# D x of a pair added by one 128x128 transpose, transposes in the odd steps, x products of 256 columns

## The diff under test

D x of a pair is added by one transpose of both `xd` tiles together, a matmul with `is_transpose` that starts the sum in PSUM, in place of two matmuls with the identity as the moving operand. The transposes of `xs` go from the step of lag 4 to that of lag 5, those of `yg` from 12 to 13, and the sums of squares from 16 to 17; so they stand in the odd steps, where the scan, the gate and the output projection are. The stages of VectorE and GpSimd that follow them move by one step too. The x products leave out the 4 columns of padding from tile 3 on: each of the three banks was written in full once, by tiles 0 to 2, and the padding columns stay.

```diff
-SPLIT_STEP, HOT_STEP = 5, 18
+SPLIT_STEP, HOT_STEP = 5, 19
...
+                first = 0 if n < 3 else PAD
                 for kt in range(KT):
                     ks = slice(kt * P, kt * P + P)
-                    ins = split_product(nc, x_bank[n % 3][:, 0:COLS], w_hi[:, n % HALVES, ks], w_lo[:, n % HALVES, ks],
-                                        K["x_hi"][:, kt, :], K["x_lo"][:, kt, :], kt == 0, kt == KT - 1)
+                    ins = split_product(nc, x_bank[n % 3][:, first:COLS], w_hi[:, n % HALVES, ks], w_lo[:, n % HALVES, ks],
+                                        K["x_hi"][:, kt, first:], K["x_lo"][:, kt, first:], kt == 0, kt == KT - 1)
...
                 rows = [slice(j * OWN, j * OWN + OWN) for j in range(2)]
-                for j in range(2):
-                    nc.tensor.matmul(bank_y[rows[j], pair * P:pair * P + P], xd[:, (2 * k + j) % XD_RING, :], K["ident"][:],
-                                     start=True, stop=False, skip_group_check=True)
+                skipped = xd[:, 2 * k % XD_RING:2 * k % XD_RING + 2, :].rearrange("p j t -> p (j t)")
+                nc.tensor.matmul(bank_y[:, pair * P:pair * P + P], skipped, K["ident"][:], start=True, stop=False,
+                                 is_transpose=True, skip_group_check=True)
...
-                if at(p, 4, 2) is not None:
-                    transpose_x(at(p, 4, 2))
-                if at(p, 12, QUAD) is not None:
-                    transpose_y(at(p, 12, QUAD))
-                if at(p, 16, PER_GROUP) is not None:
-                    sum_squares(at(p, 16, PER_GROUP))
+                if at(p, 5, 2) is not None:
+                    transpose_x(at(p, 5, 2))
+                if at(p, 13, QUAD) is not None:
+                    transpose_y(at(p, 13, QUAD))
+                if at(p, 17, PER_GROUP) is not None:
+                    sum_squares(at(p, 17, PER_GROUP))
...
-                if at(p, 5, 2) is not None:
-                    weigh(at(p, 5, 2))
-                if at(p, 13, QUAD) is not None:
-                    weigh_channels(at(p, 13, QUAD))
-                if at(p, 17, PER_GROUP) is not None:
-                    mean(at(p, 17, PER_GROUP))
+                if at(p, 6, 2) is not None:
+                    weigh(at(p, 6, 2))
+                if at(p, 14, QUAD) is not None:
+                    weigh_channels(at(p, 14, QUAD))
+                if at(p, 18, PER_GROUP) is not None:
+                    mean(at(p, 18, PER_GROUP))
...
-                if at(p, 17, PER_GROUP) is not None:
-                    root(at(p, 17, PER_GROUP))
+                if at(p, 18, PER_GROUP) is not None:
+                    root(at(p, 18, PER_GROUP))
```

## The program it belongs to

```python
proj = hidden_states @ in_proj_w.T                      # [S, 512] @ [512, 18560]
gate, xBC, dt = jnp.split(proj, [INTER, INTER + CONV_DIM], axis=-1)   # INTER = 8192 = 128 heads x 64
conv = depthwise causal convolution of xBC, 4 taps, plus conv_b
x, Bm, Cm = jnp.split(silu(conv), ...)
# chunked scan: scores = (C B^T) * exp(decays), Y = scores @ (x * dt) + carried states
Y = (Ydiag + Yoff).reshape(Bsz, S, H, P) + x * D[None, None, :, None]
yg = y * silu(gate)                                     # then RMS norm over groups of 1024 channels
out = (yg_g * rstd) * norm_w @ out_proj_w.T             # [S, 8192] @ [8192, 512]
```

## Where the time went without the edit

| what | value |
|---|---|
| time, median of 3 runs | 350.88 us (350.11 to 351.47) |
| profiled execution: its own time | 352.39 us |
| its span on the slowest core (core 7) | 350.6 us |
| spans of the eight cores | 342.7 to 350.6 us |
| TensorE matmuls busy | 317.0 us (90%) |
| TensorE weight loads busy | 245.2 us (70%) |
| VectorE busy | 270.0 us (77%) |
| ScalarE busy | 204.6 us (58%) |
| GpSimd busy | 155.9 us (44%) |
| HBM read | 70.79 MB, 203 GB/s over the span |

### Profiler output for the unedited kernel

The page is one execution under the profiler, slowest core; times in us unless marked ns, Lnnn a source line. Parts: engine busy times, 40 slices in busy tenths (PEclk is TensorE's granted clock), DMA queues, the critical chain, the costliest instruction groups (busy, mean ns, idle before and its releaser), DMA issues. The chain is left out here.

```text
span 350.6 us, 8156 instructions; the slowest of 8 cores (342.7 to 350.6 us)
## 1 busy us (share of the span) xinstructions
PE 317.0 (90%) x2803; PEld 245.2 (70%) x2803; DVE 270.0 (77%) x608; ACT 204.6 (58%) x548; POOL 155.9 (44%) x128
## 2 busy tenths in 40 slices
PE   1899999778799999999999999999999887979892
PEld 1899866667788887888878878888787424442440
DVE  4599799969998867879979978869869789742603
ACT  4655724567788877877986887877887100100000
POOL 0645321626458756656756754764764100000000
PEclk9999999899999999999999999999999999987987
DMA  7968899129989999999999899699799400000000
GB/s 213 326 228 250 277 277 248 40 59 227 316 175 229 249 272 304 323 240 305 326 290 321 265 334 286 224 301 271 227 274 291 172 0 1 2 0 0 2 0 15
DMA packets 27355, 71.54 MB, mean 204 GB/s; under 512 B 4418, under 2 KB 4550, under 8 KB 26672
## 3 DMA queue, kind: packets, MB, share of 16 engines
q1 hardware_dynamic: 27316, 71.03, 69.1%
HBM read 70.79 MB, written 0.23 MB: 203 GB/s over the span
## 5 line engine op out<-in xcount | busy, mean ns | idle before, releaser
L1499 POOL TENSOR_TENSOR w_lo<-raw_w,w_hi 128x512 fp32r<-128x512 f32 x61 | 78.5, 1287 | 74.1 <-ACT w_hi L1134 73.6
L135 DVE SCALAR_TENSOR_TENSOR v<-bank,first,v 128x256 f32<-128x256 f32 x192 | 91.7, 478 | 10.9 <-ACT v L1139 5.9
L128 PE MATMUL bank<-x_hi,w_hi 128*128 128x260 f32 x256 | 79.1, 309 | 6.7 <-DVE m_xs L1251 2.7
L130 PE MATMUL bank<-x_hi,w_lo 128*128 128x260 f32 x256 | 73.0, 285 | 0.0
L129 PE MATMUL bank<-x_lo,w_hi 128*128 128x260 f32 x256 | 72.7, 284 | 0.0
L128 PEld LDWEIGHTS bank<-x_hi,w_hi 128*128 128x128 f32 x256 | 48.5, 189 | 28.8 <-issue 17.5
L1139 ACT ACTIVATE v<-bank,first 128x256 f32<-128x256 f32 x62 | 34.7, 559 | 25.5 <-PE bank L130 25.4
L129 PEld LDWEIGHTS bank<-x_lo,w_hi 128*128 128x128 f32 x256 | 48.8, 191 | 0.0
L130 PEld LDWEIGHTS bank<-x_hi,w_lo 128*128 128x128 f32 x256 | 48.5, 190 | 0.0
L1134 ACT ACTIVATE w_hi<-raw_w 128x512 fp32r<-128x512 f32 x61 | 37.7, 618 | 0.0
L1159 ACT ACTIVATE m_e<-csb,k_tok 128x64 f32<-128x64 f32 x128 | 36.8, 337 | 0.3 <-PEq L197 0.3
(11 more groups left out here) (210 smaller groups left out, 618.0 us busy)
## 6 DMA issues: line engine op xcount, KB each, us to landing
raw_w<-in_w_main SPq DMA_DIRECT2D x64, 512.0 KB, 10.9
m_raw_o<-in_w_out SPq DMA_DIRECT2D x52, 256.0 KB, 10.8
raw_w<-in_w_pair SPq DMA_DIRECT2D x8, 512.0 KB, 10.3
csb<-cs_rows SPq DMA_DIRECT2D x16, 256.0 KB, 9.3
raw_w<-in_w_out SPq DMA_DIRECT2D x6, 512.0 KB, 12.8
m_w_dn<-in_q_dn SPq DMA_DIRECT2D x10, 256.0 KB, 12.4
q_gu<-in_q_gu SPq DMA_DIRECT2D x4, 344.0 KB, 10.3
p_wk<-in_wk_t SPq DMA_DIRECT2D x1, 1024.0 KB, 15.6
```

The costliest lines, as they stand in the source:

```text
L128: nc.tensor.matmul(out, w_hi, x_hi, start=first, stop=False)
L130: return nc.tensor.matmul(out, w_lo, x_hi, start=False, stop=last)
L135: return nc.vector.scalar_tensor_tensor(out=v[:, 0:n], in0=pre[:, PAD - lag:PAD - lag + n], scalar=conv_w[:, col, TAPS - 1 - lag:TAPS - la ...
L1499: nc.gpsimd.tensor_tensor(w_lo[:, n % HALVES, :], raw_w[:, slot(n), HID:], w_hi[:, n % HALVES, :].bitcast(F32), ALU.subtract).then_inc(S[" ...
```

## Timing with the edit

Run time went up by 3.6%.

The changed kernel takes 363.66 us (median of 4 runs, 362.84 to 367.07) where the kernel before took 351.18 us beside it; the ratio is 1.036 with an interval of 1.026 to 1.046. The forecast was 345.3 us. The profiled execution has spans of 357.0 to 365.3 us on its eight cores. No core is an exception: the loop is longer by the same amount on each of the eight. In some executions the cores of one die run slower at a lower granted clock; the times, medians and ratios of the experiments leave these executions out.

The account below looks back on a forecast made before the run. The prediction took TensorE's matmul queue as the loop's limit: 0.18, 0.15 and 0.04 us made about 0.37 us per pair, 11.5 us over 31 pairs; half given back left 5.5 us gained, so 345.3 us, range 340.5 to 349.8 us.

Parts of the forecast that it names:

- TensorE's queue sets the pace: In the loop between 160 and 200 us, TensorE's matmul queue was taken as the limit, busy 39.98 of 40 us.
- half of the 11.5 us: Over 31 pairs, half the saving was given back for VectorE, transfers, the split-weight wait and the slowest core; 5.5 us gained.
- what follows the loop: The end after 280 us, like the prologue, was said not to be touched; no time was assigned to it.
- the wait chain for the split weights: In the loop, the chain ScalarE, GpSimd, TensorE was said not to get shorter; no separate size was given.
- The three parts: Three things leaving TensorE, each once per pair: D x products, lone x transposes, padding columns; together about 0.37 us per pair.
- D x of a pair: One transpose of about 0.09 us replaces two products holding the queue for 0.27 us, saving 0.18 us.
- The columns: The x products lose 4 of 260 columns, saving 0.04 us per pair.
- The x transposes: Beside the odd step's other full-precision work they cause one change of kind less, saving an estimated 0.15 us per pair.
- The way to the other side: Transfers at their limit, back-to-back x products in bursts: waits 0.1 us a pair above the saving, 354 us; slower 0.06.

## Afterwards

### Why the prediction of 345.3 us was wrong

The prediction held that TensorE's queue sets the pace, that the change takes 0.37 us a pair from it, and that half of the 11.5 us would be given back to other limits.

- **The main cause: the moved stages turned slack into waits on TensorE.** With the D x transpose and the 256 columns alone, no stage moved, the kernel took 349.04 us, 0.8% less than before. The whole change took 363.66 us, 3.6% more. So the moves cost about 4.4%, some 15 us. (The steps alternate: the odd ones hold the scan, the gate's products and the output projection, the even ones little but the x products.) A group of four tiles takes 12.31 us without the moves, 12.66 us in the kernel before and 13.52 us in the changed kernel.

- **The larger part: the y transposes next to the gate's products.** The gate's products write the bank that holds the y transposes, and wait until VectorE has read them. Before, the x products of a tile and the scan stood in between. In the same step only the scan does, and VectorE comes to the y transposes after the taps of the tile before and after the weighing of the x transposes. In the timeline after, VectorE's rows are

```profile
234.76 0.99 DVE L135 SCALAR_TENSOR_TENSOR v<-bank,first,v 128x256 f32<-128x256 f32 x2
235.92 0.69 DVE L1259 TENSOR_TENSOR m_x_dt<-bank,w_tok 128x512 f32<-128x512 f32 x1 [0.16 <-PE bank L891]
236.53 0.41 DVE L1288 TENSOR_TENSOR m_yw<-bank,late 128x256 f32<-128x256 f32 x1
```

  and the gate's products start at 237.09, 0.15 us after 236.53 + 0.41 = 236.94, while the scan's last products had started at 236.60. That is 0.26 us lost in a plain group, and up to 1.5 us in a group where VectorE has extra work: 6.3 us over the 12 groups from tile 13 to tile 61. The forecast's sum had no term for this wait. ScalarE then waits for the gate, 19.5 us in sum where it was 0.3. With the y transposes put back alone the kernel took 355.19 us. With the x transposes put back alone, so that the y transposes stayed, it took 358.81 us. The y transposes also lengthen the odd step; no run moves them there without the wait on their bank, so how the loss divides between the two is not shown. The wait is not there for the data: it keeps two engines off one bank of PSUM. The Trainium skill, PSUM — Partial Sum Buffer, section "PSUM bank collisions raise a hardware error", says that TensorE's write and VectorE's read of one bank and quadrant at the same time raise an error even at different columns. No run here shows such a collision, since the wait stayed in every kernel.

- **The other part: a loop over four engines that has slack in the even step and none in the odd one.** The weights of the x products are split into a high part by ScalarE and a low part by GpSimd. Those of tile 4m+5 are ready 6.5 us after the x products of tile 4m+2, and these stand behind all of the odd step 4m+1. In the kernel before the loop had a little slack: the x products of tile 4m+5 started 0.18 to 0.68 us after GpSimd's low part was done, 0.38 us in the median, as here 160.06 - (158.49 + 1.28) = 0.29 us (GpSimd, then TensorE):

```profile
158.49 1.29 POOL L1499 TENSOR_TENSOR w_lo<-raw_w,w_hi 128x512 fp32r<-128x512 f32 x1 [0.39 <-ACT w_hi L1134]
...
160.06 0.37 PE L128 MATMUL bank<-x_hi,w_hi 128*128 128x260 f32 x1
```

  In the changed kernel they start 0.10 us after it in 11 of 12 groups, the least that any run shows, and TensorE loses 6.7 us over the 12 groups. What leaves the even step does not shorten this loop, and what enters the odd step lengthens it. The odd step of tile 4m+1 went from 4.19 to 5.19 us (y transposes and sum of squares 0.36, the gate's wait 0.26, x transposes 0.44, less 0.14 for D x and the columns, 5.11 in sum; in every second group a product for the down weights stood in it before, and it took 4.44), and the loop from 12.2 to 13.2 us. With the y transposes back a group took 12.79 us and the kernel 355.19 us. When also ScalarE and GpSimd made the split 0.5 us earlier it took 12.30 us, TensorE's own work, and the kernel 348.0 us (two executions); the same earlier split without any moves changed nothing (348.53 against 349.04 us). In the whole changed kernel it changed little (361.26 us), because the gate's wait took its place: at least 9.3 us over the 12 groups where it was 6.3.

- **The end of the loop.** From the first x product of the last tile to the first of the filler matmuls behind the loop (they only keep TensorE busy) it took 21.6 us before, 21.3 us without moves, 23.1 us with the y transposes back (23.0 with the split earlier too), and 24.6 to 26.2 us after. Stages that lie one step later finish later once the x products no longer fill the steps. These 3 to 4.6 us come on top of the 9.6 us that 12 groups of four tiles lost, and the prediction said that what follows the loop is not touched.

- **The step that failed first: a busy TensorE was read as room to gain by taking work off it, wherever it stands.** The claim that TensorE paces the kernel before was right: with 0.17 us a pair less work and nothing moved the group fell by 0.34 us. But the forecast asked only how much work is left, and not how long the waits between the stages had to hide. It said outright that the wait chain for the split weights "does not get shorter", and did not ask whether it gets longer. It got longer, from 12.2 to 13.2 us in a group, past the 12.3 us of work that was left on TensorE.

- **The size of the gain was also too high.** The three parts came to 0.17 us a pair, not 0.37. D x of a pair gave about 0.11 where 0.18 was expected: its transpose starts 0.09 us sooner behind the x products and holds the queue for 0.20 us, not the 0.09 us that each of four transposes in a row takes, where the two products held it for 0.27; and the first half of the scan's products behind it takes 0.05 us longer. The columns gave 0.07, where 0.04 was expected. The x transposes gave nothing by standing in the odd step, where 0.15 was expected: they hold the queue for 0.44 us there, and held it for 0.44 us in the even step, 0.35 and a first product that came 0.09 us late. With the x transposes in the odd step, the y transposes put back and the split earlier, a group takes 12.30 us; with nothing moved it takes 12.31.

- **The way to the other side** was named half right: the x products do wait for split weights. They wait because the odd step ahead of them is longer, and not because blocks of them stand back to back: with the y transposes put back and the split made earlier blocks still do, and a group takes 12.30 us. The forecast put it at 0.1 us a pair more than is saved and at 6% of the chances, and blamed bursts and transfers. The transfers went from 301 to 268 GB/s in the stretch and were not at their limit there. Where the loop has its full speed early on, some loads of weights did come late (the last point below), and that took part of the gain of the kernel without moves.

### What to carry to other kernels

Before a stage is moved to a later step, write down for each wait behind it how much work stood between the producer and the waiting engine, and what the slowest engine on the way needs in its busiest step; here 0.2 us of transposes and the stage behind them, moved by one step, cost 0.7 us in every group of four tiles. On a kernel with two kinds of steps look for the loop that crosses engines: only work outside of it is free to move, and the short step may be the one with the slack. Take the parts of a change apart: the two small ones were worth 0.8%, and the moves beside them cost 4.4%.

### What the runs showed of the hardware

- A full-precision matmul with its weights of 64 columns behind the split x products started 0.21 us after the last of them, a transpose with 128 started 0.12 us after, the usual pitch. It is a part of what the D x transpose saves. Some of it comes back behind the transpose: the eight scan products next to it take 229.63 - 229.35 = 0.28 us, where behind the two products with 64 columns they took 0.23.
- An x product of 256 columns has a pitch of 0.118 us against 0.121 us with 260 columns.
- One pace for all cores: the four quads from tile 45 to 61 took 50.63 us on all eight cores before and 54.06 to 54.09 us after, while the spans of the cores differ by 8 us. A part of the difference lies ahead of the loop: tile 4 began between 76.4 and 81.6 us before. Why the prologue differs was not tried.
- Early in the loop the kernel without moves did not keep its gain: from tile 13 to tile 45 its cores took 99.7 to 105.2 us, the kernel before 101.8 on every core, where eight groups of 0.34 us less would give 99.0. On core 3 the gate's products behind tile 21 waited for 2.33 us without a releaser in the view, and ScalarE, which makes the high part of weights, had waited for their load until just before (timeline of TensorE, then of ScalarE):

```profile
136.99 0.44 PE L144 MATMUL bank<-raw_w,late 128*64 128x128 f32 x4 [2.33 <-issue]
...
136.92 0.63 ACT L1135 ACTIVATE w_hi<-raw_w 128x512 fp32r<-128x512 f32 x1 [1.74 <-DMA raw_w<-in_w_main]
```

  Five of the eight cores show this pair of waits near 136 to 138 us; with the x transposes put back alone one core waits there for 2.24 us and the view names the load. The kernel before has no such wait from tile 13 on. So late loads are a reason why 12 groups of 0.34 us, 4.1 us, show as only 2.9 us in the kernel's time; why they came late was not tried.
